# Slot attention and experts: spreading each factor with one 512-column matmul from a masked tile, and the expert weights' high part on ScalarE

## What was changed

`fac_row` becomes 512 columns wide: row r keeps its 128 factors only in the block of columns of its own tile j and holds zeros in the other blocks, by a product with the mask `own_tile`. One matmul with `pick` (ones in the rows of one kind of factor) then gives all 512 columns of RMSB, another those of SUMB. The masks are made once at the start. The high part of the expert weights moves from VectorE to ScalarE, behind `high_half` of the step.

```diff
+        fac_row = sb("fac_row", [P, S], f32r)
+        own_tile = sb("own_tile", [2 * NQ, NT, P])
+        pick = sb("pick", [P, 2, P], f32r)
...
@@ ScalarE, body, behind high_half and fill()
+                if on(0, LAST):
+                    if lo == 0:
+                        act.wait_ge(in_ffn, 64)
+                        act.wait_ge(sum_spread, 1)
+                    part = bass.ds(k * WPART, WPART)
+                    nc.scalar.activation(w_hi[:, part], w_ffn[:, part], ACT.Copy).then_inc(w_hi_ready, 1)
...
@@ VectorE, at the start
+            nc.vector.reduce_sum(tile_of[:], ident[0:2 * NQ, 0:2 * NQ].rearrange("p (q j) -> p j q", j=NT),
+                                 AX.X).then_inc(tile_ready, 1)
...
+            nc.vector.tensor_copy(own_tile[:], tile_of[:].unsqueeze(2).broadcast_to([2 * NQ, NT, P])).then_inc(own_ready, 1)
...
+            nc.vector.tensor_copy(pick[:], pick_sum[:].unsqueeze(2).broadcast_to([P, 2, P])).then_inc(pick_ready, 1)
...
@@ VectorE, body
-                if on(0, LAST):
-                    if lo == 0:
-                        dve.wait_ge(in_ffn, 64)
-                    part = bass.ds(k * WPART, WPART)
-                    nc.vector.tensor_scalar(w_hi[:, part], w_ffn[:, part], 1.0, None, ALU.mult).then_inc(w_hi_ready, 1)
...
-                    nc.vector.tensor_copy(fac_row[0:2 * NQ, :], SMALL[0:2 * NQ, P:2 * P]).then_inc(row_ready, 1)
+                    nc.vector.tensor_tensor(fac_row[0:2 * NQ, :].rearrange("p (j t) -> p j t", t=P),
+                                            SMALL[0:2 * NQ, P:2 * P].unsqueeze(1).broadcast_to([2 * NQ, NT, P]),
+                                            own_tile[:], ALU.mult).then_inc(row_ready, 1)
...
@@ TensorE, body
-                    for j in range(NT):
-                        last = nc.tensor.matmul(RMSB[:, j * P:(j + 1) * P], sel[:, j, :], fac_row[:],
-                                                start=True, stop=True)
-                    last.then_inc(rms_spread, 1)
+                    nc.tensor.matmul(RMSB[:], pick[:, 0, :], fac_row[:], start=True, stop=True).then_inc(rms_spread, 1)
...
-                    for j in range(NT):
-                        last = nc.tensor.matmul(SUMB[:, j * P:(j + 1) * P], sel[:, NT + j, :], fac_row[:],
-                                                start=True, stop=True)
-                    last.then_inc(sum_spread, 1)
+                    nc.tensor.matmul(SUMB[:], pick[:, 1, :], fac_row[:], start=True, stop=True).then_inc(sum_spread, 1)
```

More of the change, by code:

```diff
@@ L132, in slot_attention_moe_kernel @@
         fac_hl = sb("fac_hl", [P, 2 * NQ], f32r)
-        fac_row = sb("fac_row", [P, P], f32r)
+        fac_row = sb("fac_row", [P, S], f32r)
+        own_tile = sb("own_tile", [2 * NQ, NT, P])
+        tile_of = sb("tile_of", [2 * NQ, NT])
+        pick_sum = sb("pick_sum", [P, 2])
+        pick = sb("pick", [P, 2, P], f32r)
         rms_b = sb("rms_b", [M, S])
@@ L192, in slot_attention_moe_kernel @@
             "selsum_ready sel_ready fac_set row_zeroed cwrow_zeroed")
+        tile_ready, own_ready, picks_summed, pick_ready = sems("tile_ready own_ready picks_summed pick_ready")
         idle_ready, cols_done, cols_copied, bias_sum, bias_ready = sems(
@@ L539, in _ @@
                                     ALU.add).then_inc(selsum_ready, 1)
+            nc.vector.reduce_sum(tile_of[:], ident[0:2 * NQ, 0:2 * NQ].rearrange("p (q j) -> p j q", j=NT),
+                                 AX.X).then_inc(tile_ready, 1)
+            nc.vector.reduce_sum(pick_sum[:, 0:1], ident[:, 0:2 * NQ].rearrange("p (h w j) -> p w h j", w=2, j=NT)[:, 0],
+                                 AX.XY).then_inc(picks_summed, 1)
+            nc.vector.reduce_sum(pick_sum[:, 1:2], ident[:, 0:2 * NQ].rearrange("p (h w j) -> p w h j", w=2, j=NT)[:, 1],
+                                 AX.XY).then_inc(picks_summed, 1)
+            dve.wait_ge(tile_ready, 1)
+            nc.vector.tensor_copy(own_tile[:], tile_of[:].unsqueeze(2).broadcast_to([2 * NQ, NT, P])).then_inc(own_ready, 1)
+            dve.wait_ge(picks_summed, 2)
+            nc.vector.tensor_copy(pick[:], pick_sum[:].unsqueeze(2).broadcast_to([P, 2, P])).then_inc(pick_ready, 1)
             dve.wait_ge(selsum_ready, 1)
@@ L715, in body @@
                         dve.wait_ge(row_zeroed, 1)
+                        dve.wait_ge(own_ready, 1)
                     dve.wait_ge(fac_turned, k + 3)
-                    nc.vector.tensor_copy(fac_row[0:2 * NQ, :], SMALL[0:2 * NQ, P:2 * P]).then_inc(row_ready, 1)
+                    nc.vector.tensor_tensor(fac_row[0:2 * NQ, :].rearrange("p (j t) -> p j t", t=P),
+                                            SMALL[0:2 * NQ, P:2 * P].unsqueeze(1).broadcast_to([2 * NQ, NT, P]),
+                                            own_tile[:], ALU.mult).then_inc(row_ready, 1)
                 if lo == STEPS - 2:
@@ L1072, in _ @@
             pe.wait_ge(sel_ready, 1)
+            pe.wait_ge(pick_ready, 1)
             def first_values():
```

## The computation

```python
slots = layernorm(x)
Pn = rmsnorm(ctx, input_norm_w);  k_proj, v_proj = Pn @ Wk.T, Pn @ Wv.T
for _ in range(3):                                   # rounds, for each of 4 sequences
    sn = slots * rsqrt(mean(slots * slots, -1) + 1e-6) * slot_norm_w
    scores = (sn @ Wq.T) @ k_proj.T * D ** -0.5
    attn = softmax(scores, axis=-2)                  # over the slots
    attn = attn / (sum(attn, -1, keepdims=True) + 1e-6)
    slots = gru_cell(attn @ v_proj, slots)
x = x + slots
x = x + shared_ffn(layernorm(x)) + top2_of_8_experts(layernorm(x))
```

## Baseline

| | |
|---|---|
| median of 3 runs | 261.25 us (261.02 to 261.32) |
| profiled execution | 260.2 us, span 258.5 us |
| busy share | PE 92%, DVE 80%, ACT 65%, POOL 44% |
| mean granted clock of PE | 0.973 |
| DVE copy for the high part of the weights (L681) | starts at 71.64, takes 0.41 us |
| ACT reads the sums of the exponentials (L392) | 71.80, takes 0.19 us |
| DVE reciprocal of those sums (L685) | starts at 72.02 |
| DVE attention weights (L636) | start at 77.14, 0.22 us idle before them, for ACT L414 |

### Profiler output for the unedited kernel

How to read it: one execution, slowest core, us unless ns; L and a number is a source line. 1 busy time by engine, 2 the same in 40 slices (tenths; PEclk the granted TensorE clock), 3 DMA queues, 4 the chain that set the end, 5 groups by cost and what they waited for, 6 DMA issues and landing times.

```text
span 258.5 us, 3975 instructions
## 1 busy us (share of the span) xinstructions
PE 237.8 (92%) x1180; PEld 187.6 (73%) x1180; DVE 207.7 (80%) x498; ACT 167.8 (65%) x309; POOL 112.6 (44%) x97
## 2 busy tenths in 40 slices
PE   7859899999999999999879899999699997899993
PEld 5636678888888888868557678788477884678872
DVE  4696858898888888898999998879978699566562
ACT  2527567668777768676758458675677656576770
POOL 7454535543444553221056641545505465025650
PEclk9977999999999999999999799999999999799999
DMA  6940000000000000000000000000000000001001
GB/s 186 327 132 4 0 0 1 3 0 1 0 0 0 0 0 3 0 0 4 0 1 0 0 0 4 26 15 4 0 0 11 29 0 0 0 0 42 3 0 41
DMA packets 7934, 5.39 MB, mean 21 GB/s; under 512 B 435, under 2 KB 7407, under 8 KB 7919
## 3 DMA queue, kind: packets, MB, share of 16 engines
q1 hardware_dynamic: 6687, 4.62, 6.2%
q10 hardware_dynamic: 1232, 0.59, 0.8%
HBM read 4.16 MB, written 1.05 MB: 20 GB/s over the span
## 4 chain that ended last, share of the span: by engine, by line
PE 48%; issue 19%; DVE 19%; POOL 8%; ACT 2%; DMA 1%; DVEq 0%; POOLq 0%; ACTq 0%
PE bank L940 11%; PE bank L941 10%; PE bank L942 10%; POOL g_lo L334 7%; PE bank L1018 3%; DVE work L923 3%; PE bank L1033 3%; DVE xn_tok L571 2%; PE bank L1059 2%; PE bank L1051 2%; DMA x_tok<-in_x_dram 1%; DVE zd L619 1%; PE bank L972 1%; PE bank L948 1%; DVE g_lo L850 1%
## 5 line engine op out<-in xcount | busy, mean ns | idle before, releaser
L334 POOL TENSOR_TENSOR g_lo<-work,g_hi 128x512 fp32r<-128x512 f32 x40 | 52.4, 1314 | 71.9 <-ACT g_hi L489 71.7
L923 DVE TENSOR_TENSOR work<-work,bank 128x512 f32<-128x512 f32 x64 | 43.7, 683 | 17.9 <-ACT work L515 17.2
L489 ACT ACTIVATE g_hi<-work 128x512 fp32r<-128x512 f32 x72 | 45.3, 629 | 18.5 <-DVE work L923 17.9
L515 ACT ACTIVATE work<-bank 128x512 f32<-128x512 f32 x72 | 42.5, 593 | 20.0 <-PE bank L942 13.8
L940 PE MATMUL bank<-in_lo,w_hi 128*128 128x512 f32 (+1 forms) x72 | 30.8, 428 | 2.5 <-DVE work L923 2.5
L940 PE MATMUL bank<-g_lo,w_hi 128*128 128x512 f32 x72 | 29.8, 414 | 1.7 <-POOL g_lo L334 1.0
L942 PE MATMUL bank<-in_hi,w_hi 128*128 128x512 f32 (+1 forms) x72 | 29.1, 404 | 0.0
L941 PE MATMUL bank<-in_hi,w_lo 128*128 128x512 f32 (+1 forms) x72 | 29.0, 402 | 0.0
L941 PE MATMUL bank<-g_hi,w_lo 128*128 128x512 f32 x72 | 28.9, 401 | 0.0
L942 PE MATMUL bank<-g_hi,w_hi 128*128 128x512 f32 x72 | 28.8, 401 | 0.0
L850 DVE TENSOR_TENSOR g_lo<-work,g_hi 128x512 fp32r<-128x512 f32 x32 | 22.4, 699 | 2.4 <-ACT g_hi L489 2.3
(11 more groups left out here) (154 smaller groups left out, 561.7 us busy)
## 6 DMA issues: line engine op xcount, KB each, us to landing
x_tok<-in_x_dram SPq DMA_DIRECT2D x4, 256.0 KB, 5.0
w_ffn<-in_L_ffn_Wu_dram SPq DMA_DIRECT2D x1, 1024.0 KB, 7.6
out_dram<-h_t SPq DMA_DIRECT2D x4, 256.0 KB, 2.3
w_ffn<-in_L_ffn_W_dram SPq DMA_DIRECT2D x2, 128.0 KB, 6.6
gru_nat<-in_L_xattn_gru_wih_dram ACTq DMA_DIRECT2D x1, 192.0 KB, 3.9
gru_nat<-in_L_xattn_gru_whh_dram ACTq DMA_DIRECT2D x1, 192.0 KB, 4.8
ctx_tok<-in_ctx_dram SPq DMA_DIRECT2D x1, 154.0 KB
wk_nat<-in_L_xattn_Wk_dram ACTq DMA_DIRECT2D x1, 64.0 KB, 2.9
```

The lines of the kernel that those rows point to most:

```text
L334: nc.gpsimd.tensor_tensor(g_lo[:, f % HLR, :], gc[:, f % GR, :], g_hi[:, f % HLR, :].bitcast(fp32), ALU.subtract).then_inc(g_lo_ready, 1)
L489: nc.scalar.activation(g_hi[:, f % HLR, :], src[:, f % GR, :], ACT.Copy).then_inc(g_hi_ready, 1)
L515: nc.scalar.activation(g[:, f % GR, :], UP[f % UPR][:], ACT.Gelu).then_inc(gelu_done, 1)
L923: nc.vector.tensor_tensor(gc[:, f % GR, :], g[:, f % GR, :], CB[e % 2][:], ALU.mult).then_inc(scaled, 1)
```

## On the chip

The edit cost 1.4% of the run time.

The changed kernel takes 264.8 us (median of 4 runs, 263.19 to 265.92), the kernel before 261.13 us on the same chip (260.1 to 261.32). The ratio is 1.0144, with an interval of 1.0073 to 1.0214. The profiled execution of the changed kernel took 265.92 us, its span is 264.2 us; that of before was 258.5 us. The four executions are 265.92 and 265.79 us, with a mean granted clock of 0.967 and 0.968, and 263.19 and 263.8 us, with 0.98 and 0.974: the profile is one of the first pair.

What follows compares the result with a forecast made beforehand. TensorE was taken to pace the middle steps, about 7.7 us each. A loss of 0.04 us over some nine steps, 0.4 us, plus 0.15 us ahead of the loop, led to 261.8 us, range 260.6 to 263.0.

Steps and rivals of the forecast that it cites:

- The spread itself: In each step's spreads, two 512-column matmuls hold TensorE 0.51 us instead of 0.84 us for eight small ones, 0.33 us less.
- the late squares: In middle steps, VectorE's squares end at 77.99 instead of 77.58, so TensorE waits: 0.04 us more per step.
- one longer pass: Ahead of the loop, the wider masked product delays one normalise by 0.4 us, of which 0.15 us was counted.
- On ScalarE the copy costs nothing: In the steps, the weights' high part takes ScalarE some 0.6 us where it idled 0.89 us, so costs nothing.
- the removal from VectorE changes nothing: In the steps, the high part stood on VectorE ahead of a wait for the exponentials, so its removal gives nothing.

## Review

### Why the prediction was wrong

The forecast was 261.8 us, in a range of 260.6 to 263.0 us; the kernel takes 264.8 us against 261.13 us. The direction held, the size did not, and neither did the place. The step that failed is the start: the making of the masks, ahead of the loop, stood in the sum at nothing, and no reason was given for that.

**The main cause.** The loss starts with the making of the new masks, at the start of VectorE's list. The copy of the tile mask, 16 x 512 elements, lasted 2.28 us, as it waited for two memsets of GpSimd; the statistics of the first layer norm, VectorE's first pass over the data, began at 5.21 instead of 4.09 us. With the masks made but not used, in the kernel before, the time was 263.08 against 260.89 us, 2.2 us of a loss of 3.7 us. With the change kept and the masks made by products, which took 0.67 us at the same place, it was 263.03 us; with the masks made later, 263.2 us. So the cause is shown, and its size only roughly: 1.6 to 2.2 us in the medians, 1.0 to 1.1 us directly in the profiles, and an interval of 0.3 to 2.3% for the masks alone.

- **The spread itself was right.** The prediction had TensorE's two wide matmuls save 0.33 us, the masked product take 0.41 us longer, and the late squares leave 0.04 us of loss per step. The two matmuls hold TensorE for 0.56 instead of 0.84 us, the product takes 0.68 instead of 0.28 us, the squares are waited for 0.31 us, and a middle step takes 7.70 to 7.72 instead of 7.66 us. With the high part back on VectorE, the rounds, from the first to the last attention weights, were 0.6 us longer than before (85.11 against 84.52 us); some 0.3 us of that is the eight middle steps, and 0.2 us the last step, 7.18 against 6.95 us, which was not in the sum.
- **The start was mis-sized.** The prediction counted 0.15 us ahead of the loop, for one longer pass, and did not price the mask making at all. It measured 1.12 us at the first statistics, and 1.04 and 1.10 us at the first attention weights in the two other kernels with those mask copies. The kernel before already showed the signs: a cast of eight columns (of `fac_hl`) that lasted 1.23 us beside a GpSimd subtraction, and took 0.17 us alone. The Trainium skill, "SBUF — State Buffer", section "SBUF: two separate sides", says that VectorE in its 2-port modes and GpSimd share one pair of ports, which one of them holds for a whole instruction while the other is blocked. The traces agree on the memsets: 2.28 us for the copy beside them, 0.67 us for a product in its place. They do not agree for every GpSimd operation: the same copy took 0.40 us inside the recorded span of a power of 128 x 4 elements (9.54 to 10.72), and there the measurement decides. The rows of the early sign, in the kernel before:

```profile
12.43 1.38 POOL L277 TENSOR_TENSOR in_lo<-h_t,in_hi 128x512 fp32r<-128x512 f32 x1
12.61 1.23 DVE L705 CAST fac_hl<-fac 128x8 fp32r<-128x8 f32 x1
```

- **The delay grew by the clock, in some executions.** In the changed kernel's profile the first attention weights were 3.02 us late, and TensorE was at half clock from 18.1 to 28.3 us (before: from 15.8 to 22.6 us). With the same mask copies and a clock of 0.76 from 15 to 29 us, as before, they were 1.10 us late; so 1.9 us go with the clock. With 2.05 us of pure delay in the kernel before they were 5.5 us late. Only two of the changed kernel's four executions took some 265.8 us, at a mean clock of 0.967; the others took 263.2 and 263.8 us at 0.98 and 0.974. The prediction took the clock as it was.
- **"On ScalarE the copy costs nothing" was wrong in one step of twelve.** ScalarE did have the room, as foretold. But one step took 8.19 us, in every trace with that copy on ScalarE (three), and in none with it on VectorE (five): GpSimd's subtraction began only 0.40 us ahead of a small cast, not 1.24 us as in the step before, and the cast lasted 0.91 us, up to its end. The forecast that the removal from VectorE changes nothing may be the half that failed: without the copy, VectorE's subtraction could start ahead of GpSimd's power, which then took 1.52 instead of 1.01 us. No run separates the two halves. That is 0.5 us in the profile; the medians with and without, 264.8 and 264.49 us, are too close to show it.
- **The expert part was not in the sum, as its instructions are untouched.** It took 145.36 instead of 143.75 us. The second sequence took 34.21 us with a half-clock stretch of 4 us near its end and 32.64 us without; a stretch in the first sequence cost nothing there (47.34 us with, 47.29 us without). The kernel before, only delayed, showed 145.39 us. So a delay is enough for it; all five traces with the new spread have it too, and whether the spread or the delay brings it there is not separated. Why the clock falls in one run of the same instructions and not in another stays open: with the expert part 1.0 us late (old spread) the stretch stayed at 146 us, with 1.2 us (new spread) a second one came at 190 us.

The parts of the profile are thus 1.1 us of delay and 1.9 us of clock at the start, 1.1 us in the rounds (half of it the long step), and 1.6 us of clock in the expert part. The medians cannot be split so finely: with the masks made by products and the high part back on VectorE the kernel still took 262.59 against 261.25 us, ratio 1.0067 (1.0025 to 1.0109); its profile has 0.54 us more at the start, 0.68 us in the rounds and 1.58 us in the expert part.

### What to carry to other kernels

Price the preparation of a change as carefully as its loop: one-off instructions ahead of the first data are on the path as soon as they outlast the data's arrival (here at 4.09 us), and a copy beside a memset of GpSimd may last as long as the memset. Where VectorE and GpSimd run side by side, look for an operation whose duration differs between its occurrences; it shows who waits for whom, and moving another operation by half a microsecond can bring the meeting into a loop that had none. When a kernel changes by 1 or 2 us, compare the granted clock stretch by stretch before explaining a part whose instructions did not change.

### What was not expected of the hardware

- A small copy can be held through two GpSimd instructions: 2.28 us across memsets of 1.38 and 0.95 us. A product of the tile with itself was not held (0.67 us for the same output).
- Where TensorE's half clock falls is fixed neither by the instructions nor simply by the delay. The same turn of the expert weights, with some 1.95 us of idle TensorE ahead of it, was followed by 1.2 GHz in the profiles with the change and in that of the delayed kernel before, and by 2.4 GHz in that of before and in that of before with unused masks; the difference was 1.6 us.
- A delay at the start can more than double: 2.05 us became 5.5 us, with two half-clock stretches ahead of the first attention weights (from 10 to 14 and from about 20.5 to 31 us). It need not: 1.1 us stayed 1.1 us.
